# Residual sums kept in PSUM up to the layer norm, in a two-layer decoder on eight cores

## What was changed

The add at the end of a sublayer writes its sum into the PSUM bank of the output instead of x in SBUF. Statistics and normalisation read it there, and the normalisation writes x in SBUF as before. In the first expert sublayer the sums over experts are still gathered in x, and only the last expert's writes PSUM. Because the sum now stays in its bank until the normalisation is over, the next transposes go to another bank, and transposes, queries, router logits and the two expert outputs change their banks. All five order strings are new; the one of TensorE has 94 unread products where it had 103.

```diff
-                s.Y, s.KEYS, s.VALUES, s.QUERIES = bank[2][:, 0:T], bank[0][:, 0:T], bank[1][:, 0:T], bank[3][:, 0:T]
+                s.Y, s.KEYS, s.VALUES, s.QUERIES = (bank[i][:, 0:T] for i in (2, 0, 1, 2))
...
-                s.DOWN = [bank[2 + i][:, 0:T] for i in range(2)]
-                s.XT, s.LOGITS, s.SPREAD = bank[2][:, 0:T], bank[3][:, 0:SEQS * 8], bank[3]
+                s.DOWN = [bank[3 - i][:, 0:T] for i in range(2)]
+                s.XT, s.LOGITS, s.SPREAD = bank[3][:, 0:T], bank[2][:, 0:SEQS * 8], bank[2]
...
             def softmax(g, s, inputs, following=None):
-                transposes(g.Y, g.x, normed=inputs.normed).then_inc(s.xT_ps.sem, 1)
-                g.spare = g.bank[3] if s.cross else g.bank[1]
+                transposes(g.XT, g.x, normed=inputs.normed).then_inc(s.xT_ps.sem, 1)
+                g.spare = g.bank[2] if s.cross else g.bank[1]
...
-            def stats(g, s):
-                for b in range(SEQS):
-                    last = nc.vector.bn_stats(g.bn[:, b, :], g.x[:, b, :])
+            def stats(g, s, summed):
+                for b in range(SEQS):
+                    last = nc.vector.bn_stats(g.bn[:, b, :], summed[:, b * C:(b + 1) * C])
...
-            def normalise_x(g, s):
+            def normalise_x(g, s, summed):
                 dv.wait_ge(s.rstd.sem, s.rstd.at(1))
                 for b in range(SEQS):
-                    ts(g.x[:, b, :], g.x[:, b, :], g.mv[:, b, 0:1], g.rstd[:, b:b + 1],
+                    ts(g.x[:, b, :], summed[:, b * C:(b + 1) * C], g.mv[:, b, 0:1], g.rstd[:, b:b + 1],
                        ALU.subtract, ALU.mult).then_inc(s.normed.sem, 1)
...
-                tt(g.flat, g.Y, g.flat, ALU.add).then_inc(s.added.sem, 1)
+                tt(g.Y, g.Y, g.flat, ALU.add).then_inc(s.added.sem, 1)
                 yield
                 dv.wait_ge(s.added.sem, s.added.at(1))
-                stats(g, s)
+                stats(g, s, g.Y)
...
-                stt(g.flat, g.DOWN[0], 0.5, g.flat, ALU.mult, ALU.add).then_inc(s.added.sem, 1)
+                stt(g.DOWN[0], g.DOWN[0], 0.5, g.flat, ALU.mult, ALU.add).then_inc(s.added.sem, 1)
...
-                        last = stt(g.x[:, b, :], g.DOWN[e % 2][:, b * C:(b + 1) * C], g.coef[:, b, e:e + 1],
+                        down = g.DOWN[e % 2][:, b * C:(b + 1) * C]
+                        last = stt(down if e == E0 else g.x[:, b, :], down, g.coef[:, b, e:e + 1],
                                    g.x[:, b, :], ALU.mult, ALU.add)
```

More of the change, by code:

```diff
@@ L86 @@
     "SP":
-        "220022112220021122200122212222000000111100010100111111",
+        "202120120011222001221222222222000000111100100100111111",
     "PE":
[L89 to L93, removed]
+        "2222222222220200012201101001100211022011212102202222222122122022222022022022102222012212212200122100"
+        "0000000012100111111021000001110002010100000000010000000111000101110000110100101110011100000011000001"
+        "0010110100110001010000000001110001111111111011001111111101111111101111111001110111100020100011000000"
+        "0010001022221101222211101101101110111102201110221000120100000000120222222222112122222211022120000110"
+        "11111111100011020000101111011111101111001111",
     "ACT":
-        "0000100222111021101221002211222200221220010010222211110000000000101001110010110110000000000111101001"
-        "11111110111100000101100011111110000100011100110101011000001111111111",
+        "0000100111211001120220112022202100100011211001002020000220101010101101012010012001021002000111110100"
+        "21111111201100001011000101111101001001100110101001011000111100111111",
     "POOL":
-        "01020222110220122122222222222200000100000010100111011000000000010111111111111111110100100001011111",
+        "01001120122222202120200001020202001011020001012201011000000011101211211111211111210100101000111101",
     "DVE":
-        "2000000110010111110100110110000111100000000101000100100110110001000011101100011101110000000000000010"
-        "0110111100011111111001101101111111111000000000111010001011111111001000001110100000011110111000100011"
-        "11011110110111111",
+        "2000110001001110111000110110000111100000000011000010100110110001000110110110110001100000101000010010"
+        "1100011101010111110110110101101111110000100000111010001011111111100001010011000000011111110010011111"
+        "11000111110101101",
 }
@@ L675, in experts1 @@
                 transposes(g.XT, g.x, normed=inputs.normed).then_inc(s.xT_ps.sem, 1)
+                g.spare = g.bank[2]
                 yield
@@ L795, in softmax @@
                 sc.wait_ge(s.xT_ps.sem, s.xT_ps.at(1))
-                act_fn(g.xT[:], g.Y, ACT.Copy).then_inc(s.xT_f.sem, 1)
+                act_fn(g.xT[:], g.XT, ACT.Copy).then_inc(s.xT_f.sem, 1)
                 yield
@@ L1035, in linear @@
                 yield
-                normalise_x(g, s)
+                normalise_x(g, s, g.Y)
                 yield
@@ L1178, in experts1 @@
                 dv.wait_ge(s.y.sem, s.y.at(1))
-                stt(g.flat, g.DOWN[0], 0.5, g.flat, ALU.mult, ALU.add).then_inc(s.added.sem, 1)
+                stt(g.DOWN[0], g.DOWN[0], 0.5, g.flat, ALU.mult, ALU.add).then_inc(s.added.sem, 1)
                 yield
                 dv.wait_ge(s.added.sem, s.added.at(1))
-                stats(g, s)
+                stats(g, s, g.DOWN[0])
                 yield
-                normalise_x(g, s)
+                normalise_x(g, s, g.DOWN[0])
                 yield
@@ L1221, in experts @@
                         dv.wait_ge(s.comb.sem, s.comb.at(s.n))
-                        stats(g, s)
+                        stats(g, s, g.DOWN[E0 % 2])
                         yield
-                normalise_x(g, s)
+                normalise_x(g, s, g.DOWN[E0 % 2])
                 yield
```

## The computation

```python
# x: (32, 128, 128), ctx: (32, 128, 96), float32
def _layernorm(x, axis=-1, eps=1e-05):
    m = jnp.mean(x, axis=axis, keepdims=True)
    v = jnp.var(x, axis=axis, keepdims=True)
    return (x - m) / jnp.sqrt(v + eps)
...
x = _layernorm(x + _L0_attn_ref(x, ...))        # linear attention
x = _layernorm(x + _L0_xattn_ref(x, ctx, ...))  # 16 heads of 8, softmax, biases
x = _layernorm(x + _L0_ffn_ref(x, ...))         # shared SwiGLU + 7 experts of 352, top 1
x = _layernorm(x + _L1_attn_ref(x, ...))        # 16 heads, window of 64
x = _layernorm(x + _L1_xattn_ref(x, ctx, ...))  # 16 heads, softmax
x = _layernorm(x + _L1_ffn_ref(x, ...))         # shared SwiGLU + 8 experts of 64, top 2
```

## Where the time went without the edit

| what | value |
|---|---|
| measured time, median of 3 | 227.31 us |
| span of the profiled execution, slowest core (core 6) | 223.3 us |
| spans of the eight cores | 216.8 to 223.3 us |
| TensorE matmul busy | 196.8 us (88%) |
| VectorE busy | 134.5 us (60%) |
| ScalarE busy | 94.6 us (42%) |
| GpSimd busy | 81.7 us (37%) |
| chain that ended last | TensorE 59%, VectorE 20%, ScalarE 4%, DMA 4%, GpSimd 3% |
| granted TensorE clock, 32 to 60 us | 0.82 of full speed |
| granted TensorE clock, 60 to 208 us | 1.00 |

### One profiled run, no edit

One profiled execution on the slowest core, in us unless ns is written; L12 is line 12 of the kernel. 1 busy time (PEld: TensorE's weight loads), 2 busy tenths in 40 slices (PEclk: granted clock), 3 DMA queues, 4 the chain that ended last, 5 costly groups with the idle time before them and its releaser, 6 DMA issues.

```text
span 223.3 us, 5333 instructions; the slowest of 8 cores (216.8 to 223.3 us)
## 1 busy us (share of the span) xinstructions
PE 196.8 (88%) x2101; PEld 153.5 (69%) x2118; DVE 134.5 (60%) x373; ACT 94.6 (42%) x248; POOL 81.7 (37%) x110
## 2 busy tenths in 40 slices
PE   7988569789998999999998999977999979998870
PEld 2457334468786998999997896844587646887650
DVE  0367655922449768455854863477467565777963
ACT  2077233375433564555453446201537205635330
POOL 9409677333212755766445251010001010105161
PEclk9999999975799999999999999999999999999998
DMA  5916367450000140000021000141100210000000
GB/s 97 285 39 222 105 207 155 185 189 8 0 3 0 50 143 19 0 0 4 0 81 64 0 4 1 47 164 37 42 4 29 74 48 3 3 3 1 0 26 23
DMA packets 10249, 13.21 MB, mean 59 GB/s; under 512 B 1584, under 2 KB 7664, under 8 KB 10224
## 3 DMA queue, kind: packets, MB, share of 16 engines
q1 hardware_dynamic: 10224, 12.87, 18.9%
HBM read 7.78 MB, written 0.26 MB: 36 GB/s over the span
## 4 chain that ended last, share of the span: by engine, by line
PE 59%; DVE 20%; issue 4%; SPq 4%; ACT 4%; DMA 4%; POOL 3%; DVEq 0%; POOLq 0%; ACTq 0%
PE pair L729 8%; PE pair L575 7%; PE pair L750 7%; DVE row_max L1043 5%; PE pair L586 5%; PE pair L425 5%; PE pair L589 4%; PE pair L426 4%; PE pair L427 4%; PE pair L538 4%; DMA q_stack<-parts 4%; DVE x L971 2%; DVE work L1138 2%; PE pair L571 2%; PE pair L533 2%
## 5 line engine op out<-in xcount | busy, mean ns | idle before, releaser
L917 POOL TENSOR_TENSOR work<-work 128x256 f32<-128x256 f32 (+1 forms) x56 | 41.2, 736 | 46.8 <-DVE work L1138 39.7
L425 PE MATMUL pair<-xT_hi,w_lo 128*128 128x256 f32 (+1 forms) x116 | 37.7, 325 | 1.9 <-DVE work L1138 1.7
L832 ACT ACTIVATE work<-pair 128x256 f32<-128x256 f32 (+1 forms) x58 | 22.2, 383 | 38.4 <-PE pair L427 37.9
L1043 DVE TENSOR_REDUCE row_max<-pair 128x8 f32<-128x1024 f32 x24 | 28.4, 1219 | 11.7 <-PE pair L538 11.6
L1138 DVE SCALAR_TENSOR_TENSOR work<-work,pair 128x256 f32<-128x256 f32 (+1 forms) x58 | 23.6, 415 | 18.9 <-ACT work L833 18.6
L875 POOL TENSOR_TENSOR rstd<-var,half 128x2 f32<-128x2 f32 x12 | 8.3, 693 | 68.3 <-DVE var L966 68.3
L426 PE MATMUL pair<-xT_hi,w_hi 128*128 128x256 f32 (+1 forms) x116 | 32.6, 281 | 0.0
L427 PE MATMUL pair<-xT_lo,w_hi 128*128 128x256 f32 (+1 forms) x116 | 32.5, 280 | 0.0
L750 PE MATMUL pair<-busy 128*128 128x512 bf16 x103 | 30.4, 414 | 2.0 <-POOL half L869 1.3
L811 ACT ACTIVATE work<-pair 128x1024 f32<-128x1024 f32 (+1 forms) x30 | 24.9, 853 | 16.8 <-PE pair L575 16.5
L729 PE MATMUL pair<-plain,work 128*128 128x128 f32 (+1 forms) x192 | 28.5, 275 | 0.0
(11 more groups left out here) (138 smaller groups left out, 279.5 us busy)
## 6 DMA issues: line engine op xcount, KB each, us to landing
raw<-in_split SPq DMA_DIRECT2D x8, 352.0 KB, 4.7
k_stack<-parts SPq DMA_DIRECT2D x18, 128.0 KB, 2.3
q_stack<-parts SPq DMA_DIRECT2D x18, 128.0 KB, 2.1
plain<-in_plain SPq DMA_DIRECT2D x3, 384.0 KB, 4.3
plain<-in_plain SPq DMA_DIRECT2D x2, 320.0 KB, 4.6
raw<-in_split SPq DMA_DIRECT2D x2, 320.0 KB, 4.9
plain<-in_plain SPq DMA_DIRECT2D x2, 256.0 KB, 2.9
plain<-in_plain SPq DMA_DIRECT2D x1, 392.0 KB, 3.5
```

The source lines that it names most:

```text
L425: mm(out, wl, hi, start=True, stop=False)
L917: po.tensor_tensor(g.hidden_of(s, u)[0:n, :], g.gate[0:n, i, :], g.up[0:n, i, :], ALU.mult).then_inc(s.hid.sem, 1)
L1043: nc.vector.tensor_reduce(g.row_max[:, b, 2 * NG * hf:2 * NG * (hf + 1)], g.pair[hf][:].rearrange("p j (g k) -> p (j g) k", g=NG), AX, ALU ...
```

## Forecast, written ahead of the run

It took TensorE to bound the kernel between layer norms and VectorE where the change acts; four normalisation pairs giving 2.1 us, with no net time from the other terms, led to 225.2 us, 8 times in 10 between 222.8 and 228.0 us.

## Measured

The kernel now needs 4.7% less time.

The changed kernel takes 216.73 us (median of 4 runs, 216.60 to 216.91); the kernel before took 227.42 us beside it. The ratio is 0.9533 with a 95% interval of 0.949 to 0.9577, so 4.7% less. On another chip the same changed kernel gave 215.69 against 225.95 us, a ratio of 0.9547 (0.9453 to 0.9641).

The account below looks back on a forecast made before the run.

Parts of the forecast that it names:

- the norms: Normalisations after each sublayer: a PSUM source cuts 550 to 344 ns, 4.9 us of VectorE time; 2.1 us on the chain.
- the order: New order strings of all engines: follow the shorter norms, may add or hide a wait of about a microsecond.
- The unread products: Filler products on TensorE: nine fewer take no time off the path, as they fill gaps.
- The mechanism: Layer norms: SBUF-to-SBUF normalisation and GpSimd hinder each other; a PSUM source removes that; pairs about 0.6 us.
- the four disturbed pairs: Normalisation pairs slowed beside GpSimd: three give back 0.5 us each; with the pair at 213.39 us, 2.1 us.
- The bank roles: Changed PSUM banks: no added wait, as queries reach the sum's bank only after transposes needing the normalised rows.
- The strongest way to the other side: Order moves a gap or thins unread products, low clock lasts or returns: costs 3 us, ends at 228.2; slower 0.20.

Follow-up runs that it names:

- run 7: Not a label of a run: in "one had run 7 us alone" it is a verb and a duration; before the change, group 1 ran alone.

## Review

### Why the prediction was wrong

**The main cause.** The new order makes most of the gain, and the sums in PSUM the smaller part. With the new order alone, sums in SBUF and banks as before, the kernel took 220.47 us where the kernel before took 229.4 on the same chip: 8.9 us (5.6 between the quickest runs, 9.5 in the mean span of all cores). With the sums in PSUM alone, in the old order, it took 228.53 us: 0.9 us (0.6 and 2.1). Both together gave 10.7 us (227.42 to 216.73). The prediction had 2.1 us for the norms and a microsecond either way for the order, and came to 225.2 us with a range down to 222.8.

**The step that failed** is the sentence that the new order "should follow the shorter norms, and may add or hide a wait of about a microsecond". It was put as a remainder and not worked out. Two things in it moved the time.

- *A shorter path.* On the fastest core of each execution the last normalisation starts at 213.9 us before and at 205.1 us with the new order alone, 8.8 us earlier. The core before had a clock of 0.97 up to 30 us and 0.94 from there to 45 us, the other 1.00; that is worth 1.8 us at most (an estimate: 0.03 x 30 + 0.06 x 15), so at least 7 us of it is path. The first normalisation comes 2.3 us earlier (25.1 to 22.8), the stretch from the first experts to the second cross attention takes 61.2 instead of 63.4 us, and the two groups end 1 us apart where one had run 7 us alone.
- *The clock.* Between 175 and 200 us, 16 of 40 cores have a granted clock below 0.9 in the five kernels of this case that have the old order behind the first experts, and none of 40 in the five that have the whole new one there (one profiled execution each). On core 0 of the kernel before, the stretch from group 0's to group 1's second cross attention normalisation took 19.4 us, and 16.3 us on core 7, which kept the clock. Since the slowest core counts, it costs most when it strikes a core that has lost the clock already in the first cross attention. Taking 17 unread products out of the new order there brought the loss back on all eight cores and 4.9 us with it (220.59 against 215.69 us on one chip, leaving out one run at 242.57; 4.3 between the quickest). Giving the old late interleaving nearly the new counts of unread products did not take the loss away (4 of 8 cores, 223.66 us). So both count: where the groups leave TensorE waiting, and what fills that. Busy time of the engines on these two cores of the kernel before, core 0 and then core 7 (the number behind POOL is the granted clock):

```profile
180.00:185.00 5.00, 4.89 (x45) 4.16 (x45) 2.16 (x10) 4.10 (x8) 0.73 (x1) 1.00 0.01 2
185.00:190.00 5.00, 5.00 (x72) 4.22 (x76) 2.32 (x13) 1.79 (x5) 0.00 (x0) 0.55 0.02 3
```

```profile
180.00:185.00 5.00, 4.80 (x45) 3.87 (x44) 2.23 (x8) 3.78 (x9) 0.67 (x1) 1.00 0.01 2
185.00:190.00 5.00, 5.00 (x136) 4.52 (x138) 3.93 (x17) 2.22 (x5) 0.06 (x1) 1.00 0.01 3
```

Of the clock, the Trainium skill says in "TensorE: Matmul & The Clock Gate", "The HAM clock gate", that "the default state is throttled, and activity releases the throttle", with 1.2 and 2.4 GHz as its two states. The traces agree in part. Without the 17 products the clock fell to 0.50 (1.2 GHz) after TensorE had been busy 2.82 of 5 us, and came back after 10 us in which it was busy throughout; with them it had been busy 4.77 of 5 us and the clock stayed at 1.00. But in the kernel before, core 0 lost the clock and core 7 kept it, and they had been busy alike: 3.73 and 3.55 of 5 us from 170 us on, 4.50 and 4.64 in the next 5, 4.89 and 4.80 in the next. What decides between two such cores, no run here shows.

**The unread products.** The prediction said that fewer of them take no time off the path, as they fill gaps. Its count was wrong too (20 fewer, not 9). The reason is wrong, and the effect nearly right: in the chain of waits before, runs of 22, 7, 5 and 9 are among its longest pieces in the first 35 us (12.1 us together). Leaving out 18 of them in the old order brought the first normalisation forward by about 1 us, yet the clock then fell on all eight cores in the first cross attention, and the time did not move (ratio 0.9988, interval 0.9867 to 1.0109). The mean granted clock over all cores and runs was 0.957 against 0.968, the mean span 220.9 us in both, leaving out one run at 246.35.

**The norms.** The mechanism was right. On every core of the kernel before, the 14 of 24 normalisations that ran with GpSimd idle took 333 to 349 ns each; beside GpSimd nine of the other ten took 0.75 to 1.08 us and one 0.34. With the source in PSUM, the ten that ran beside GpSimd took 399 to 411 ns, and the others 397 to 413. One such pair on core 7 of the changed kernel:

```profile
73.13 0.73 DVE L973 TENSOR_SCALAR x<-pair,mv,rstd 128x128 f32<-128x128 f32 x2 [0.41 <-POOL rstd L877]
73.17 0.74 POOL L919 TENSOR_TENSOR work<-work 128x256 f32<-128x256 f32 x1
```

The Trainium skill's "SBUF — State Buffer", "SBUF: two separate sides", calls the port pair that VectorE and GpSimd share an exclusive lock, held for a whole instruction, which a VectorE operation in a 2-port mode asks for; "VectorE: DVE Perf Modes", "Why PSUM operands drop a tier", says that such a mode needs both SBUF read ports, so by these rules a PSUM source has no need of the lock, and the trace agrees. The size was off in both directions:

- a PSUM normalisation was put at 344 ns and took 404 on average (a pair 0.73 us, not 0.6), so VectorE's time fell by 3.5 us (12.2 to 8.7) and not by 4.9, and the four disturbed pairs on the chain could give back 0.4 us each, 1.6 us, and not 2.1;
- of this the old order gave back 0.9 us. In the new order four pairs are disturbed (1.30, 1.32, 1.87 and 1.39 us), where it had been six in the old one, and there the PSUM source is worth 2.8 us on a core at full clock, between kernels that ran on different chips. What it is worth depends on the order around it.

**The bank roles** add no wait, as was said: with them and without, in the new order and with sums in SBUF, 220.20 and 220.47 us.

**The strongest way to the other side** in the prediction, a new order that thins out the unread products so that the clock is lost and 3 us with it, named a true mechanism; in this change it worked for the new order. In the first cross attention the clock stays at 1.00 from 30 to 75 us on none of 32 cores with the old order up to the first experts and on 33 of 56 with the new one, in one profiled execution each of eleven kernels. But some core of the eight loses it in each execution, and the slowest core gained nothing in that stretch (44.0 to 45.0 us).

**What stays open.** The profiled executions differ by 8.3 us (223.3 to 215.0) and the measured times by 10.7. The loss of clock after 175 us, which strikes other cores each time and cost 3.2 us on the core above, would account for the rest; the one profiled execution before shows it only on cores that were not the slowest. That is argued and not shown. Which single swap of steps in the late order saves the clock was not tried.

### What to carry to other kernels

When a change brings a new order of steps, price the order first: compare it with the old one stretch by stretch, look where one group runs alone and where TensorE waits, and give it a range of several per cent. Read the granted clock of every core and not only of the slowest: a loss that strikes two of eight cores in one execution costs whenever it falls on the core that is behind. Filler products, whose result nobody reads, are neither free nor useless; take them out only with a look at the clock in the stretch that follows.

### What had not been expected

- 17 products of zeros, nine of which take 2.11 us together, in 7 us of a 204 us span, hold 4.9 us of the time.
- Cores that run the same program at the same time differ: in one execution of the changed kernel the spans were 204.4 to 212.5 us, with clocks from 0.992 down to 0.958, and the difference arises in one stretch (the fastest and the slowest core start their first normalisation at 22.8 and 23.2 us and the third, which is group 0's in the first cross attention, at 51.5 and 59.6).
- With GpSimd idle, the normalisation is quicker from SBUF than from PSUM: 0.60 against 0.73 us for a pair. The PSUM source pays only because GpSimd is at work beside it. The Trainium skill's "VectorE: DVE Perf Modes", "Why PSUM operands drop a tier", has PSUM operands in a slower mode than SBUF ones in float32, and the direction agrees.
